# A four-layer graph and memory network on one core: next graph head shown in the item in front of it, closing norms inside the diagonal block, graph products 128 columns wide

**Trace summary.** How to read it: one execution, slowest core, us unless ns; L and a number is a source line. 1 busy time by engine, 2 the same in 40 slices (tenths; PEclk the granted TensorE clock), 3 DMA queues, 4 the chain that set the end, 5 groups by cost and what they waited for, 6 DMA issues and landing times.

```text
span 3381.9 us, 42188 instructions
## 1 busy us (share of the span) xinstructions
PE 2282.8 (68%) x14066; PEld 1574.5 (47%) x14066; DVE 1777.8 (53%) x6185; ACT 1042.1 (31%) x1966; POOL 1985.9 (59%) x2078
## 2 busy tenths in 40 slices
PE   5356674756656676767686768686877676765776
PEld 4234453543434454545454545554544444444555
DVE  3636455362645555556565656565565555126543
ACT  3132232322223232424242433343432222222323
POOL 0054665747566677777777776767667777750000
PEclk7566665676666787879787988898888788887888
DMA  2023433424333344443434343434333434332110
GB/s 56 14 81 88 122 98 93 122 86 124 91 111 107 100 125 132 116 134 114 134 113 138 108 139 101 131 105 117 102 114 111 121 108 121 111 97 96 63 56 19
DMA packets 164632, 348.20 MB, mean 103 GB/s; under 512 B 38816, under 2 KB 91712, under 8 KB 160192
## 3 DMA queue, kind: packets, MB, share of 16 engines
q0 software_dynamic: 98624, 269.62, 27.9%
q1 hardware_dynamic: 65792, 75.90, 7.0%
HBM read 333.83 MB, written 11.53 MB: 102 GB/s over the span
## 4 chain that ended last, share of the span: by engine, by line
PE 33%; POOL 23%; DVE 20%; issue 11%; ACT 8%; DVEq 2%; DMA 2%; SPq 0%; ACTq 0%; POOLq 0%
POOL ring L617 23%; PE acc L696 12%; PE turn L687 6%; PE wide L799 3%; DVE kv L1145 3%; ACT att_p L941 2%; DMA ring<-in_kv_table,idxT 2%; PE rowsum L668 2%; PE wide L742 2%; PE wide L743 2%; ACT pt_sb L892 1%; DVE att_m L1173 1%; DVE pos L1216 1%; DVE sims L1208 1%; DVE pos L1210 1%
## 5 line engine op out<-in xcount | busy, mean ns | idle before, releaser
L617 POOL DMA_INDIRECT ring<-in_kv_table,idxT x2048 | 1975.3, 964 | 1036.5 <-issue 601.6
L696 PE MATMUL acc<-kv,pt_sb 128*128 128x32 f32 (+1 forms) x3968 | 639.8, 317 | 97.2 <-ACT pt_sb L892 96.9
L696 PEld LDWEIGHTS acc<-kv,pt_sb 128*128 128x128 f32 x3968 | 602.3, 234 | 146.5 <-ACT pt_sb L892 146.5
L668 PE MATMUL rowsum<-ring,w_block 128*32 128x256 f32 x4096 | 355.1, 458 | 297.6 <-DMA ring<-in_kv_table,idxT 292.8
L892 ACT ACTIVATE pt_sb<-turn 128x512 f32<-128x512 f32 (+2 forms) x608 | 328.2, 562 | 439.4 <-PE turn L687 438.5
L799 PE MATMUL wide<-kv,qT 128*128 128x512 f32 (+3 forms) x576 | 305.4, 671 | 159.6 <-DVE gs L1145 119.1
L668 PEld LDWEIGHTS rowsum<-ring,w_block 128*32 128x32 f32 x4096 | 108.3, 120 | 500.0 <-DMA ring<-in_kv_table,idxT 338.1
L687 PE MATMUL turn<-ident,kv 128*128 128x128 f32 x1280 | 236.8, 330 | 71.0 <-ACT kv L906 27.0
L799 PEld LDWEIGHTS wide<-kv,qT 128*128 128x128 f32 x576 | 124.5, 235 | 306.3 <-issue 306.3
L1173 DVE TENSOR_REDUCE att_m<-wide 128x1 f32<-128x128 f32 (+14 forms) x120 | 147.0, 1225 | 216.9 <-PE wide L799 211.8
L1145 DVE CUSTOM_DVE_ANT_0 kv<-wide,att_p 128x2048 f32<-128x2048 f32 x56 | 128.3, 2292 | 220.1 <-ACT att_p L941 220.1
(11 more groups left out here) (228 smaller groups left out, 3286.7 us busy)
## 6 DMA issues: line engine op xcount, KB each, us to landing
kv<-in_adj SPq DMA_DIRECT2D x32, 1024.0 KB, 5.0
ring<-in_kv_table,idxT POOLq DMA_INDIRECT x2048
wq_pair<-in_Wq SPq DMA_DIRECT2D x64, 128.0 KB
v_dram<-sums_sb SPq DMA_DIRECT2D x128, 64.0 KB
kv<-v_dram SPq DMA_DIRECT2D x16, 512.0 KB, 4.1
att_p<-in_Wo SPq DMA_DIRECT2D x16, 512.0 KB, 5.6
xt<-in_x SPq DMA_DIRECT2D x16, 64.0 KB
x_dram<-x SPq DMA_DIRECT2D x16, 64.0 KB
```

What stands on the lines that cost most here:

```text
L617: pool.indirect_dma_start(ring[:, slot, i, :], None, kv_table, bass.IndirectOffsetOnAxis(idxT[:, r % 3, u:u + 1], 0))\
L668: mm = pe.matmul(rowsum[32 * k:32 * k + 32, 0:ROW], w_block[:, at:at + 32], ring[:, slot, k, :], start=(tk == 0), stop=(tk == 3))
L696: mm = pe.matmul(dst, pt_sb[:, q % 2, b * P:(b + 1) * P], rhs(4 * q + b), start=(q + b == 0), stop=(q == len(widths) - 1 and b == widths[q ...
```

**Timings so far.**

- three runs: 3368.63, 3371.64 (median), 3379.38 us
- the profiled execution: 3383.6 us, its span 3381.9 us
- busy in the span: PE 68%, PEld 47%, DVE 53%, ACT 31%, POOL 59%
- chain that ended last: PE 33%, POOL 23%, DVE 20%, issue 11%, ACT 8%
- mean granted clock of PE: 0.77 (1.0 is 2.4 GHz, 0.5 is 1.2 GHz)

**Task.**

```
h = x @ W ; e = leaky(src[i] + dst[j]) per head (4 heads of 32) ; mask by adj
x += layernorm(softmax(e) @ h) * gamma + beta                 # graph layer
q = x @ Wq (8 heads of 128); per head the 16 best of 128 x 128 product keys,
k, v = softmax(16 scores) weighted sums of gathered table rows # 16384 rows per head
x += causal_softmax(q k^T) v @ Wo                             # memory layer
x += softmax(adj * (x @ H_v)) @ x                             # mixing layer
x += routed two-layer network, one of 32 experts per row
```

**Modification.** Three edits, in all engines' programs alike.

1. *Shown ahead.* Each item in front of a step with a graph head ends with that head's `show_head` on PE and its bend on ACT (the item's new field `ahead`). In a step PE's order stays as it was, but ACT bends before it copies `q`. In an `end` that closes a graph tile between two steps, PE shows the next head before it waits for the norms, and the wait for `xn1T` moves from there into the next step. DVE's copy of the two attention heads out of PSUM (`o_sb`, formerly the last thing in a step) becomes `take_sums`, behind the next step's logits or at the start of `own`; the `end` of a tile is thereby no longer behind it.
2. *Closing in the diagonal block.* Where the graph tile is completed by a row tile's last step (g = 2 and 7 to 15), the close moves from `end` into the `own` that follows: on DVE behind the maximum of the block, ahead of the scaling of its outputs. The loads and stores that go with it on SP move too.
3. *Wide products.* `sum_head` multiplies each turned block by all 128 columns of `h_all` and not by the head's 32; three quarters of the result are not read.

```diff
-    def step(fetch, g=None, k=None, q=None, s=0, end=(0, 0, 0)):
+    def step(fetch, g=None, k=None, q=None, s=0, end=(0, 0, 0), close=True):
...
-            add("end", end, (1,), g=g_end, k=k_end)
+            add("end", end, (1,), g=g_end if close else None, k=k_end)
+        return None if close else g_end
...
+    for it, after in zip(items, items[1:]):
+        it["ahead"] = after["g"] if after["kind"] == "step" and it["kind"] != "graph" else None
...
 # PE, own_keys
                 fetch(it["fetch"][1])
+                if it["g"] is not None:
+                    turn_xn1(it["g"])
...
                 mm.then_inc(y_made, 1)
+                if it["ahead"] is not None:
+                    show_head(it["ahead"])
 # PE, sum_head
-                             lambda b: h_all[:, b * P + s * GD:b * P + (s + 1) * GD],
-                             acc[:, 2 * P + s * GD:2 * P + (s + 1) * GD]).then_inc(gat_summed, 1)
+                             lambda b: h_all[:, b * P:(b + 1) * P], acc[:, 2 * P:3 * P]).then_inc(gat_summed, 1)
 # PE, step
-                if m is not None:
-                    show_head(m)
+                after(pe, xn1T_in, it["heads"] // STEPS)
...
+                if it["ahead"] is not None:
+                    show_head(it["ahead"])
 # PE, end
                 fetch(it["fetch"][1])
+                fetch(it["fetch"][2])
+                if it["ahead"] is not None:
+                    show_head(it["ahead"])
                 if g is not None:
-                    pe.wait_ge(xn1_made, g + 1)
-                    pe.transpose(turn[0][:, 0:P], xn_tmp[:, :], ident[:, :]).then_inc(xn1T_made, 1)
-                fetch(it["fetch"][2])
-                if g is not None:
-                    pe.wait_ge(xn1T_in, g + 1)
+                    turn_xn1(g)
 # ACT: in step, ahead of the picks
-                if m is not None:
-                    after(act, p_turned, chunks_of(it["met"]))
-                    bend(m, att_p[:, 0:N])
 # ACT: at the end of own, step and end
+                bend_ahead(it)
 # DVE, own_keys
+                take_sums()
...
                 fetch(it["fetch"][1])
+                if it["g"] is not None:
+                    close_graph(it["g"])
                 dve.wait_ge(own_p, 2 * d + 2)
 # DVE, step
                     graph_logits(m, masked_dst, att_p[:, 0:N])
+                take_sums()
...
                 if main:
-                    dve.wait_ge(o_made, met(q, 2 * s) // 2 + 1)
-                    dve.tensor_copy(o_sb[:, 2 * s:2 * s + 2, :], acc[:, 0:2 * P].rearrange("p (e n) -> p e n", e=2))\
-                       .then_inc(o_in, 1)
+                    unread.append((q, s))
```

More of the change, by code:

```diff
@@ L66, in plan_steps @@
     for s in range(4):
-        step([1, 0, 1], g=8 + s, k=4 + s, q=0, s=s, end=[1, 1, 1] if s == 3 else (0, 0, 0))
+        left = step([1, 0, 1], g=8 + s, k=4 + s, q=0, s=s, end=[1, 1, 1] if s == 3 else (0, 0, 0), close=False)
     g = 12
     for n in range(1, tiles):
-        own(n - 1, [1, 1])
+        own(n - 1, [1, 1], left)
         extra = 1 <= n <= 4
@@ L77, in plan_steps @@
             k = 4 * (n + 1) + s
-            step(counts[s], g=g if g < 4 * tiles else None, k=k if k < 4 * tiles else None, q=n, s=s,
-                 end=[1, 1, 1] if s == 3 else (0, 0, 0))
+            left = step(counts[s], g=g if g < 4 * tiles else None, k=k if k < 4 * tiles else None, q=n, s=s,
+                        end=[1, 1, 1] if s == 3 else (0, 0, 0), close=s < 3)
             g += 1
         assert count["pair"] == 16 * (n + 1)
-    own(tiles - 1, [0, 0])
+    own(tiles - 1, [0, 0], left)
+    for it, after in zip(items, items[1:]):
+        it["ahead"] = after["g"] if after["kind"] == "step" and it["kind"] != "graph" else None
+    items[-1]["ahead"] = None
     return items
@@ L563, in _ @@
                 if it["kind"] == "end":
[L564 to L567, removed]
-                    if g is not None:
-                        sp.wait_ge(x1_made, g + 1)
-                        sp.dma_start(x1_dram[g * P:(g + 1) * P, :], x1[:, :]).then_inc(x1_out, 16)
+                    if it["g"] is not None:
+                        close_graph(it["g"])
                     store_all(it)
@@ L757, in graph @@
                 kept = it["kept"]
+                after(pe, xn1T_in, it["g"])
                 for s in range(STEPS):
@@ L831, in step, with turn_xn1 @@
                     values_of(2 * s + 1).then_inc(o_made, 1)
+                if it["ahead"] is not None:
+                    show_head(it["ahead"])
+            def turn_xn1(g):
+                pe.wait_ge(xn1_made, g + 1)
+                pe.transpose(turn[0][:, 0:P], xn_tmp[:, :], ident[:, :]).then_inc(xn1T_made, 1)
             def end(it):
@@ L931, in own_keys @@
                 fetch(it["fetch"][1])
+                if it["g"] is not None:
+                    take_xn1(it["g"])
                 for half in range(2):
@@ L1009, in step, with bend_ahead, take_xn1 @@
                     copy_chunks(chunk_widths(q), p_turned, p_copied, chunks_before(q, 2 * s + 1))
+                bend_ahead(it)
+            def bend_ahead(it):
+                if it["ahead"] is not None:
+                    bend(it["ahead"], att_p[:, 0:N])
+            def take_xn1(g):
+                act.wait_ge(xn1T_made, g + 1)
+                act.activation(xn1T[:, g, :], turn[0][:, 0:P], ACT.Copy).then_inc(xn1T_in, 1)
             def end(it):
@@ L1020, in end @@
                 fetch(it["fetch"][1])
+                fetch(it["fetch"][2])
+                bend_ahead(it)
                 if g is not None:
-                    act.wait_ge(xn1T_made, g + 1)
-                    act.activation(xn1T[:, g, :], turn[0][:, 0:P], ACT.Copy).then_inc(xn1T_in, 1)
-                fetch(it["fetch"][2])
+                    take_xn1(g)
             for it in plan:
@@ L1325, in step, with take_sums @@
                 if main:
+                    unread.append((q, s))
+            unread = []
+            def take_sums():
+                for q, s in unread:
                     dve.wait_ge(o_made, met(q, 2 * s) // 2 + 1)
@@ L1328, in step, with close_graph @@
                        .then_inc(o_in, 1)
+                    dve.drain()
+                unread.clear()
+            def close_graph(g):
+                if g + 1 < T:
+                    dve.wait_ge(adj_in, 16 * (g + 1))
+                    dve.tensor_scalar(edge_hide, adj_next, 0.0, HIDE, ALU.is_le, ALU.mult).then_inc(hide_ready, 1)
+                dve.drain()
+                norm(ln_tmp[:, :], g_out[:, :])
+                dve.drain()
+                dve.tensor_tensor(ln_tmp[:, :], ln_tmp[:, :], gamma_b[:, :], ALU.mult)
+                dve.wait_ge(xt_in, 16 * (g + 1))
+                dve.tensor_tensor(xn_tmp[:, :], xt[:, :], beta_b[:, :], ALU.add)
+                dve.drain()
+                after(dve, x1_out, 16 * g)
+                dve.tensor_tensor(x1[:, :], ln_tmp[:, :], xn_tmp[:, :], ALU.add).then_inc(x1_made, 1)
+                dve.drain()
+                norm(xn_tmp[:, :], x1[:, :]).then_inc(xn1_made, 1)
+                dve.drain()
             def end(it):
@@ L1336, in end @@
                 if g is not None:
[L1337 to L1346, removed]
-                fetch(it["fetch"][1])
[L1348 to L1353, removed]
+                    close_graph(g)
+                fetch(it["fetch"][1])
                 fetch(it["fetch"][2])
```

11 lines of the change are left out of this document (8 added, 3 removed).

**Outcome.** Change in run time: -2.8%.

The changed kernel takes 3280.84 us (median of 4 runs, 3277.86 to 3283.77), against 3375.51 for the kernel before, measured beside it (4 runs, 3368.63 to 3386.74): ratio 0.9716, 95% interval 0.9686 to 0.9746. A second set gave 3279.28 us, 0.9695 (0.9665 to 0.9725). The forecast was 3290, in a range of 3250 to 3345.

The account below looks back on a forecast made before the run. POOL's gathers bound row tiles 5 to 8, the step's chain, with PE's cold head sums largest, tiles 0 to 4. Terms -12, -22, -65.6 and +17 make -82 us: 3300 from the profiled span, 3290 from the median; range 3250 to 3345.

Parts of the forecast that it names:

- The terms before row tile 5: Savings in the first graph tile (-12 us), row tile 0 (-22) and row tiles 1 to 4 (-65.6).
- the first graph tile: Three head periods of 10.7 us become 6.2 with wide products; -12 us before the first gather (0 to -13.6).
- The rule that I weighed there: Transposes do not count as busy work for PE's clock, so wide products could leave it low; then 3363 us.
- the width 38 us: Row tiles 1 to 4: wide products save 3.2 us in each of twelve cold heads, -38 us.
- the order 27.6: Row tiles 1 to 4: earlier bends save 10 us and four closes between steps 17.6.
- the 3.2 us a head of the wide products: Saving per cold graph head in row tiles 1 to 4, between ends of 1.6 and 4.05 us.
- The close between two steps: An `end` between two steps: showing the next head earlier saves 4.4 us each, four times in tiles 1 to 4.
- the price of a block: Close moved into the diagonal block: +2.5 us each in row tiles 5 to 8, 3.8 us per block behind, before gains.
- That the clock does not follow: Rival: the 32 columns are not what keeps PE's clock low; only about -9 us, 3363 us; 10%.
- The rival with the clock high everywhere: All heads save 4.05 us or more and the diagonal blocks cost little: 3258 us; 12%.
- That the gathers take it back: Rival: POOL's waits for PE become waits for something else; -12 + 17, 3377 us; 3%.
- The slower rival: Each of nine diagonal blocks from tile 5 on pays 13.2 us, outweighing the savings: +20, 3391 us; 5%.

Follow-up runs that it names:

- spin_in_gaps: Kernel with every close in the end of the step, plus unread 128-column products where PE only waits in early heads: 3269.65 us, 0.9679, control 3270.10.
- after_narrow: Changed kernel with products 32 columns wide again, so the order alone: 3323.90 us, 0.9845 of the kernel before.
- after_64: Changed kernel with products 64 columns wide, two heads at a time: 3308.40 us, 0.9778 of the kernel before.

**Why the prediction was right, and where it was not.**

**Right: what bounds each stretch, with one limit.** The terms before row tile 5 were -12, -22 and -65.6; the profile has -12.1, -23.7 and -63.5. The miss lies behind it: +17 in the forecast, -0.6 in the profile. POOL's waits for PE marked where something could be saved. But that each microsecond saved on the chain there is one of POOL's wait did not hold: 75 us of waiting are left in row tiles 1 to 4, and shorter first heads took nothing from them (spin_in_gaps).

**Right: the first graph tile.** The period of a head is 6.9 us (87.69 to 94.63) where I had 6.2, and the first gather comes 12.1 us sooner where I had 12; with 32 columns DVE waits 10.41 us again. The 6.2 rested on 4.5 us saved by a head, more than the 4.05 that I had worked out as the most; 3.8 were saved, and what I had taken off for the first rise covered most of the difference. What I drew from the two levels in the earlier trace rows was correct for work without a pause. The rule that I weighed there (the Trainium skill, TensorE: Matmul & The Clock Gate, Part 4: PE-mode transpose) did not decide: heads of which half the instructions are turns run at 1.00 in the windows above.

**Right in the sum, wrong in its parts: row tiles 1 to 4.** I gave the width 38 us there and the order 27.6. Alone, the width saves 27 and the order 48 (784.5 - 736.2), and together 63.5. Two terms were mis-sized. The first is the 3.2 us a head of the wide products: alone they took 1.9 us from a head, since the clock rose only within the head and PE did not come to it at the high level, near the 1.6 that I had as the lower end. The second is the order, whose effect on the clock I put at nothing: five of the twelve heads are warm with it alone, 17.6 us, and these cannot be saved again by the width. The close between two steps came near its 4.4. From the end of the last values before it to the first turns of the head behind it, the four closes add up to 96.3 us of PE's time before, 97.9 with the width alone, 73.5 with the order alone and 75.1 in the changed kernel: 5.3 to 5.7 each. That the sum came out is luck: too much for the width, too little for the order, and an overlap that I had not counted cancel out.

**Wrong in its size and place: the diagonal block.** The chain on DVE was right to 0.05 us. The step that failed is the price of a block: 2.5 us in row tiles 5 to 8 and 3.8 behind, 29 for nine blocks, where the medians give about 10 in all. In tiles 5 to 8, where I had 10, it is 0.5 (654.7 against 654.2): PE's being late stays within the slack there, 0.3 us being POOL's longest wait. In tiles 9 to 12 the four blocks cost 9 to 17 (689.3 and 683.7 with the moved close, 671.9 and 674.6 without), where I had 15. The gain of edit 1 beside them was mis-sized the other way: without the moved close these tiles take 17 to 20 us less than before, and not the 10 that I gave it (0.9 a tile and two bends of 1.1 in three of them). The first wait of row tile 12 shows both, before (5.79), after (8.26) and without the second edit (3.29):

```profile
2409.78 0.94 POOL L617 DMA_INDIRECT ring<-in_kv_table,idxT  x1 [5.79 <-PE rowsum L668]
```

```profile
2313.13 0.94 POOL L626 DMA_INDIRECT ring<-in_kv_table,idxT  x1 [8.26 <-PE rowsum L677]
```

```profile
2296.00 0.94 POOL L626 DMA_INDIRECT ring<-in_kv_table,idxT  x1 [3.29 <-PE rowsum L677]
```

**The rivals.** That the clock does not follow is out: width alone gave 64 us. (The sum of this rival, -12 - 20.6 + 17 + 5, is -10.6 and not -9; nothing hangs on it.) The rival with the clock high everywhere did not come: in the changed kernel the first heads of a row tile still begin at 0.50. Where the unread products made them warm (spin_in_gaps), it gained nothing. That the gathers take it back is out for the change as a whole, but waiting for gathered rows is what covers the first two heads of a row tile. The slower rival had the right mechanism at the wrong price: a block pays 2 to 4 us where it is not covered (9 to 17 by the profiles, over four), not 13.

**What to carry to other kernels.**

Before adding up the worth of two edits, ask whether both remove the same wait; run each alone, since a right sum can hide two wrong terms. Price moved work per stretch by who waits there: one move was free where the other engine set the pace and cost 2 to 4 us each time where it did not. And a slow instruction is worth speeding up only where something waits for it at that place: heads 1 to 2 us shorter changed nothing behind a wait for gathered rows.

**What the runs showed of the hardware.**

With turns and products of 32 columns PE stayed at 0.50 through a whole head (9.4 us, busy without a gap) in twelve heads of row tiles 1 to 4 of the kernel before and in seven of after_narrow. This is no rule without exception: four other heads of the kernel before began at 0.50 with the same products and took 6.4 to 6.6 us, one of them in the last two of the earlier trace rows. With 64 columns the heads of the first graph tile, which follow one another without a pause, ran at 1.00 (DVE's wait 5.86 us for 10.41), but the same seven single heads stayed at 0.50 (after_64). With 128 columns these begin at 0.50 and rise within the head (7.1 to 8.0 us in the changed kernel). A product of 128 columns where a quarter is read cost next to nothing at the high clock (sixteen of the issued products in 2.01 us against 1.93; a whole head 6.1 us against 5.9), so columns that nobody reads can be the cheaper choice. I had not expected that an order alone would do for five of twelve heads what I had put down to the width.
